# Building the first attention stacks with TensorE selection matmuls instead of a trip through DRAM

### What is the reference?

```python
mod = (_silu(c) @ wmod).reshape(4, 6, 1, 128)
sa, ca, ga, sb, cb, gb = (mod[:, i] for i in range(6))
ga, gb = (sign * max(abs(g), 0.25) for g in (ga, gb))      # sign is +1 for g >= 0
h = layernorm(x) * (1 + ca) + sa
Q, K, V = (h @ W.T split into 16 heads of 8 for W in (W_Q, W_K, W_V))
Q, K = rope(Q), rope(K)                                     # x * cos + flip(x) * sin
attn = softmax(causal(Q @ K.T / sqrt(8)))
x = x + ga * ((attn @ V) @ W_O.T)
h = layernorm(x) * (1 + cb) + sb
p = softmax(h @ Wr); topv, topi = top_k(p, 2); topv /= sum(topv)
rank = cumsum(one_hot(topi)); kept where rank <= capacity
x = x + gb * sum over e of w_e * (gelu(h @ W1[e] + b1[e]) @ W2[e] + b2[e])
```

### What does the change do?

For groups 0 and 1 (slots 0 to 3 of each stack of batch 0) the rows of the stack are selected and placed by TensorE. A bf16 matrix of zeros and ones for each side, piece and slot is cut from the identity; the product of it with a piece, summed over the three pieces in PSUM, is one slot of a stack, and ScalarE or VectorE copies it there ("pick" and "lift" for slots 0 and 1 ahead of the groups, "spread" for slots 2 and 3 within group 0). Slots 4 to 7 still come from DRAM. The rotary and the subtractions of batch 0 are all on VectorE; those of its K side were on GpSimd. All stores are issued by SyncE. The layer norm and the projections of batch 1 move from the start into group 0, and its rotary, stores and stack loads to later slots of groups 0 to 2. GpSimd builds the constants after the first normalisation.

```diff
-    start = [("ln1", 0), ("ctr",), ("wtr",), ("silu_w",), ("norm1", 0), ("modt",), ("htr", 0), ("proj", 0, 1),
-             ("proj", 0, 0)]
-    start += turn(0) + [("stack", 0, 0), ("stack", 0, 1)] + [("bc", b) for b in range(B)]
-    start += [("vset",), ("v", 0), ("ln1", 1), ("norm1", 1), ("htr", 1), ("proj", 1, 0), ("proj", 1, 1)]
+    start = [("ln1", 0), ("ctr",), ("wtr",), ("silu_w",), ("norm1", 0), ("modt",), ("htr", 0), ("vset",),
+             ("proj", 0, 0), ("rope", 0, 0), ("high", 0, 0), ("store", 0, 0, 0), ("proj", 0, 1), ("v", 0), ("bc", 0),
+             ("rope", 0, 1), ("high", 0, 1), ("store", 0, 1, 0), ("bc", 1), ("pick", 0), ("rest", 0, 0), ("rest", 0, 1),
+             ("mid", 0, 0), ("store", 0, 0, 1), ("mid", 0, 1), ("store", 0, 1, 1), ("pick", 1),
+             ("low", 0, 0), ("store", 0, 0, 2), ("low", 0, 1), ("store", 0, 1, 2), ("bc", 2), ("bc", 3), ("pick", 2),
+             ("lift", 0), ("lift", 1), ("ln1", 1), ("stack", 0, 0), ("stack", 0, 1)]
     beside = {}
...
+    for n, it in zip((2, 3, 6, 7), [("spread", side, slot) for slot in range(PAIR, 2 * PAIR) for side in range(2)]):
+        put(0, n, it)
...
-        first = ((1, ("ln1", b)), (5, ("norm1", b)), (9, ("htr", b)), (13, ("proj", b, 0)), (17, ("proj", b, 1)))
-        for n, it in (first if b > 1 else ()) + ((76, ("v", b)),):
-            put(g, n, it)
-
-        for n, pair in zip((17, 23, 36, 25, 29, 42, 32, 47) if b > 1 else (0, 2, 12, 4, 7, 17, 10, 22),
+        at = (1, 5, 9, 13, 17) if b > 1 else (None, 1, 4, 9, 11)
+        for n, it in zip(at + (76,), (("ln1", b), ("norm1", b), ("htr", b), ("proj", b, 0), ("proj", b, 1), ("v", b))):
+            if n is not None:
+                put(g, n, it)
+
+        for n, pair in zip((17, 23, 36, 25, 29, 42, 32, 47) if b > 1 else (13, 16, 26, 18, 21, 31, 24, 36),
                            [t[i:i + 2] for i in range(0, len(t), 2)]):
             put(g, n, *pair)
-        put(g, 50 if b > 1 else 28, ("stack", b, 0), ("stack", b, 1))
+        put(g, 50 if b > 1 else 42, ("stack", b, 0), ("stack", b, 1))
...
+        def lift_ps(side, slot):
+
+            return ps[:, HALVES + PAIR * side + slot, :]
...
+            sp.wait_ge(half_done, 3)
+            sp.dma_start(halves[ROWT:P, :], halves[0:ROWT, :]).then_inc(half_ld, 16)
+
             for it in SCHEDULE:
-                if it[0] == "store" and it[1] + it[2]:
+                if it[0] == "store":
 
                     b, side, i = it[1:]
                     sp.wait_ge((high_done, mid_done, piece_done)[i][side], b + 1)
                     store_piece(sp, b, side, i)
-                elif it[0] == "store":
-                    continue
                 elif it[0] == "stack":
 
                     b, side = it[1:]
@@ -417,13 +429,11 @@
                     if b:
                         load_stack(sp, b, side, 0, SLOTS_H, stack_ld[b])
                     else:
-                        load_stack(sp, 0, side, 0, PAIR, head_ld)
-                    if (b, side) == (0, 0):
-                        sp.wait_ge(half_done, 3)
-                        sp.dma_start(halves[ROWT:P, :], halves[0:ROWT, :]).then_inc(half_ld, 16)
+                        load_stack(sp, 0, side, 2 * PAIR, SLOTS_H, stack_ld[0])
                     if (b, side) == (0, 1):
-                        for i in range(2):
-                            load_stack(sp, 0, i, PAIR, SLOTS_H, stack_ld[0])
+                        sp.wait_ge(lifted[1], PAIR)
+                        for slot in range(PAIR, 2 * PAIR):
+                            sp.wait_ge(freed(("spread", 1, slot)), reads(("spread", 1, slot)))
                         sp.wait_ge(ones_done, 1)
...
+            pool.memset(picks, 0.0).then_inc(picks_zero, 1)
...
+                        pool.wait_ge(xhat_done, NT)
                         constants()
-                elif it[0] == "rope" and it[1:] != (0, 0):
+                elif it[0] == "rope" and it[1]:
...
+                elif kind == "pick":
+                    i = it[1]
+                    if i == 0:
+                        pe.wait_ge(picks_done, 1)
+                    for side in range(2):
+                        pe.wait_ge((high_done, mid_done, piece_done)[i][side], 1)
+                        for slot in range(PAIR):
+                            last = nc.tensor.matmul(lift_ps(side, slot), picks[:, side, i, slot, :], piece[side][:, i, :],
+                                                    start=(i == 0), stop=(i == PIECES - 1))
+                            if i == PIECES - 1:
+                                last.then_inc(picked, 1)
+                elif kind == "spread":
+                    side, slot = it[1:]
+                    for i in range(PIECES):
+                        last = nc.tensor.matmul(to, picks[:, side, i, slot, :], piece[side][:, i, :],
+                                                start=(i == 0), stop=(i == PIECES - 1))
+                    last.then_inc(misc_full, 1)
...
-                        pe.wait_ge(head_ld, STACK_LD)
+                    if g == 0 and u < PAIR:
+                        for side in range(2):
+                            pe.wait_ge(lifted[side], u + 1)
                     elif g == 1 and u == 0:
+                        for slot in range(PAIR, 2 * PAIR):
+                            for side in range(2):
+                                read(("spread", side, slot))
+                    elif g == 2 and u == 0:
                         pe.wait_ge(stack_ld[0], STACK_LD)
...
+            act.wait_ge(ident_done, 1)
+            act.wait_ge(picks_zero, 1)
+            columns = ident[:, :].rearrange("p (a s d) -> p s a d", a=HALVES, d=DK)[:, 0:2 * PAIR]
+            for side in range(2):
+                for n, i in enumerate(PRODUCTS[side]):
+                    rows = picks[:, side, i].rearrange("p s (a r) -> p s a r", a=HALVES)
+                    last = nc.scalar.copy(rows[:, :, :, n * DK:(n + 1) * DK], columns)
+            last.then_inc(picks_done, 1)
...
+                elif kind == "lift":
+                    act.wait_ge(picked, it[1] + 1)
+                    nc.scalar.copy(stack_q[0][:, it[1], :], lift_ps(0, it[1])).then_inc(lifted[0], 1)
+                elif kind == "spread":
+                    side, slot = it[1:]
+                    nc.scalar.copy((stack_q, stack_k)[side][0][:, slot, :], full(it)).then_inc(freed(it), 1)
...
+                elif kind == "rope" and it[1] == 0:
+                    side = it[2]
+                    written(("proj", 0, side))
+                    link(nc.vector.tensor_tensor(rope_s[side][:, :], rope_s[side][:, :], sin_sb[:, :], ALU.mult))
+                    nc.vector.tensor_tensor(rope_c[side][:, :], rope_c[side][:, :], rope_s[side][:, :], ALU.add
+                                            ).then_inc(rope_done[side], 1)
+                elif kind == "rest" and it[1] == 0:
+                    side = it[2]
+                    dve.wait_ge(high_done[side], 1)
+                    nc.vector.tensor_tensor(rope_s[side][:, :], rope_c[side][:, :], piece[side][:, 0, :], ALU.subtract
+                                            ).then_inc(rest_done[side], 1)
+                elif kind == "low" and it[1] == 0:
+                    side = it[2]
+                    dve.wait_ge(mid_done[side], 1)
+                    nc.vector.tensor_tensor(piece[side][:, 2, :], rope_s[side][:, :], piece[side][:, 1, :], ALU.subtract
+                                            ).then_inc(piece_done[side], 1)
+                elif kind == "lift":
+                    dve.wait_ge(picked, PAIR + it[1] + 1)
+                    nc.vector.tensor_copy(stack_k[0][:, it[1], :], lift_ps(1, it[1])).then_inc(lifted[1], 1)
```

More of the change, by code:

```diff
@@ L150 @@
 SCHEDULE = schedule()
-IN_MISC = ("wtr", "ctr", "modt", "htr", "proj", "v", "bc", "b1tr", "mtr", "otr", "ontr", "oproj", "h2tr", "logit", "rank")
+IN_MISC = ("wtr", "ctr", "modt", "htr", "proj", "v", "bc", "b1tr", "mtr", "otr", "spread", "ontr", "oproj", "h2tr", "logit", "rank")
 MISC = {it: n for n, it in enumerate(it for it in SCHEDULE if it[0] in IN_MISC)}
@@ L303, in block_kernel @@
         b1_raw = flat[0:E * FC, at + 6 * D:at + 6 * D + P]
+        n = 2 * PIECES * 2 * PAIR * P // 2
+        picks = flat[:, at + 6 * D + P:at + 6 * D + P + n].bitcast(BF16).rearrange("p (x i s m) -> p x i s m", x=2, i=PIECES,
+                                                                               s=2 * PAIR)
         xs = [carve(i * SB * ROW, SB * ROW, ("p (b r) -> p b r", {"r": ROW})) for i in range(2)]
@@ L325, in block_kernel @@
         piece_st = [sem(f"piece_st{i}") for i in range(2)]
-        head_ld = sem("head_ld")
         stack_ld = [sem(f"stack_ld{b}") for b in range(B)]
@@ L335, in block_kernel @@
         out_st = sem("out_st")
+        picks_zero, picks_done, picked, lifted = sem("picks_zero"), sem("picks_done"), sem("picked"), [sem(f"lifted{i}") for i in range(2)]
```

(6 more changed lines are left out.)

### Where does the old version spend its time?

One profiled execution on the slowest core, in us unless ns is written; L12 is line 12 of the kernel. 1 busy time (PEld: TensorE's weight loads), 2 busy tenths in 40 slices (PEclk: granted clock), 3 DMA queues, 4 the chain that ended last, 5 costly groups with the idle time before them and its releaser, 6 DMA issues. The chain is left out here.

```text
span 371.7 us, 6745 instructions
## 1 busy us (share of the span) xinstructions
PE 261.1 (70%) x2526; PEld 164.7 (44%) x2526; DVE 224.3 (60%) x568; ACT 149.2 (40%) x217; POOL 161.6 (43%) x199
## 2 busy tenths in 40 slices
PE   2736438976888687988978988752179999999000
PEld 2213213422344334345444433332079999999000
DVE  5525966969576865976968583276345555531055
ACT  3042223743655536446755375511043333323050
POOL 5364900044701749351405351767201665667522
PEclk9979657988799988899998998965579999999655
DMA  5059777040549242557001004201340444311182
GB/s 183 0 178 171 184 187 104 3 131 2 151 121 136 68 131 78 145 127 120 4 3 37 24 4 142 82 7 38 95 129 2 134 128 144 126 58 40 42 242 85
DMA packets 38463, 35.18 MB, mean 95 GB/s; under 512 B 4379, under 2 KB 34692, under 8 KB 38432
## 3 DMA queue, kind: packets, MB, share of 16 engines
q1 hardware_dynamic: 33856, 24.91, 28.5%
q0 software_dynamic: 3712, 9.07, 7.5%
q10 hardware_dynamic: 864, 0.79, 0.7%
HBM read 18.06 MB, written 16.92 MB: 94 GB/s over the span
## 5 line engine op out<-in xcount | busy, mean ns | idle before, releaser
L942 ACT ACTIVATE probs<-ps 128x1024 f32<-128x1024 f32 x80 | 81.2, 1024 | 75.5 <-PE ps L680 72.0
L1091 DVE TENSOR_REDUCE mx<-ps 128x2 f32<-128x768 f32 (+1 forms) x96 | 79.1, 863 | 10.7 <-PE ps L680 9.9
L634 POOL DMA_INDIRECT back_dram<-probs,dst x40 | 41.8, 1045 | 45.6 <-DVE probs L1226 33.2
L779 PE MATMUL ps<-probs,v_sb 128*32 128x256 f32 (+3 forms) x512 | 52.4, 486 | 0.7 <-ACT probs L942 0.7
L680 PE MATMUL ps<-halves 64*128 64x128 bf16 (+2 forms) x640 | 52.2, 244 | 0.0
L626 POOL DMA_INDIRECT slot_dram<-h,slot x32 | 32.0, 999 | 37.8 <-DVE slot L1182 29.2
L672 PE MATMUL ps<-stack_q,stack_k 50*128 50x512 bf16 (+3 forms) x256 | 33.9, 325 | 14.1 <-DMA stack_q<-neg_t 7.4
L977 ACT ACTIVATE probs<-ps,b_t 128x640 f32<-128x640 f32 x32 | 25.4, 795 | 39.8 <-PE ps L852 38.9
L672 PE MATMUL ps<-stack_k,stack_q 48*128 48x512 bf16 (+3 forms) x256 | 34.3, 330 | 5.7 <-DVE mx L1091 2.9
L680 PEld LDWEIGHTS ps<-halves 64*128 64x128 bf16 x640 | 31.3, 103 | 15.7 <-issue 5.0
L866 PE MATMUL ps<-rope_s,probs 128*128 128x128 f32 x320 | 37.1, 275 | 0.2 <-ACT probs L977 0.2
(11 more groups left out here) (158 smaller groups left out, 423.2 us busy)
## 6 DMA issues: line engine op xcount, KB each, us to landing
piece_k<-piece SPq DMA_DIRECT2D x24, 128.0 KB, 2.4
slot_dram<-empty POOLq DMA_DIRECT2D x8, 330.0 KB, 3.8
probs<-slot_dram SPq DMA_DIRECT2D x8, 330.0 KB, 3.6
piece_q<-piece SPq DMA_DIRECT2D x18, 128.0 KB, 2.4
stack_q<-piece_q SPq DMA_DIRECT2D x6, 384.0 KB, 6.5
stack_k<-piece_k SPq DMA_DIRECT2D x6, 384.0 KB, 9.3
back_dram<-empty POOLq DMA_DIRECT2D x8, 256.0 KB, 3.6
rope_c<-in_L_ffn_W SPq DMA_DIRECT2D x8, 256.0 KB, 3.7
```

Source lines behind the costliest of these rows:

```text
L634: pool.indirect_dma_start(back_dram[:, :], bass.IndirectOffsetOnAxis(ap=dst[:, e, n:n + 1], axis=0), y_sb[e % 2][:, n, :], None, bounds_ch ...
L779: last = nc.tensor.matmul(ps_o[VW * j:VW * (j + 1), kc * P:S], v_sb[b % 2][:, kc, h, :], probs[:, g % 2, u, a, col:col + w], start=(kc == ...
L942: nc.scalar.activation(probs[:, g % 2, u, :, :], pair(it), ACT.Exp, scale=SCALE).then_inc(exp_done, 1)
L1091: last = nc.vector.tensor_reduce(mx[g % 2][:, :, j, tiles - 1], to[:, :, col:col + tiles * P], AX.X, ALU.max)
```

### How fast was the old version?

| | before |
|---|---|
| time, median of 3 runs | 378.51 us (377.45 to 378.56) |
| profiled execution, its own time | 373.56 us |
| its span, first to last instruction | 371.7 us |
| mean granted clock of TensorE | 0.851 |
| PE busy (matmul) | 261.1 us, 70% |
| DVE (VectorE) busy | 224.3 us, 60% |
| POOL (GpSimd) busy | 161.6 us, 43% |
| ACT (ScalarE) busy | 149.2 us, 40% |

### What was expected?

The prediction took a chain, not one engine, to bound the kernel around the change: batch 0's stack store, landing and reload. 7 us earlier, minus 4 of VectorE work, plus 4 of wait: about 7, 371.5 us from 378.51, range 367.0 to 376.0.

### Faster or slower?

The edit cost 2.4% of the run time.

The kernel became slower. Its median is 382.94 us (380.92 to 384.40, 4 runs) against 377.98 us (372.17 to 378.56, 4 runs), 5.0 us or 1.3% by the medians; the ratio is 1.0245, 95% interval 1.0168 to 1.0322. The ratio compares undisturbed runs alone and the medians all runs, which is why the two differ.

What follows compares the result with a forecast made beforehand.

Steps and rivals of the forecast that it cites:

- The first maximum starts near 28.5 us.: Start of group 0: without store, landing and reload, the first row maximum comes 7 us earlier than 35.42.
- About 4 us of VectorE work handed back and about 4 us of wait saved in group 0: Group 0: batch 1's normalisation and evacuations add about 4 us; stores behind the maxima's transfer save some 4 of 5.72.
- the sum: Whole kernel: 7 us earlier start, minus 4 of VectorE work, plus 4 of saved wait, about 7 us gained.
- Kept to the end because the later groups run as before.: Groups after group 0: they run as before, so the gain of about 7 us lasts to the end.
- The slower way that I named: SyncE's queue ahead of the maxima: delays them past 52.48 us, holds batch 1's stack back; 381 us, slower at 0.08.

### Why was the prediction wrong?

The forecast was 371.5 us, 7 us faster; measured were 382.94 us, about 5 us slower by the medians.

- **The main cause.** The load of the stacks of batch 1, 1.5 MB, was moved to a later place in the schedule, directly ahead of the transfer that carries the row maxima of group 1, so the maxima, ready at 53.2 us, were issued at 60.48 and took 10.1 us to land among the loads. TensorE waited 13.16 us ahead of that group's second pass, which started at 70.58 us in place of 63.66. With this load alone put behind that transfer, and all else of the change kept, the maxima were issued at 55.59, the wait was 1.04 us, the second pass started at 58.16, and the kernel took 373.75 us, 0.9864 of the kernel before (0.9743 to 0.9985).
- **"The first maximum starts near 28.5 us."** It started at 27.66, 7.8 us earlier than before. That fits the reading that the store and reload of the first stacks held the start. How much of it the selection on TensorE brought, and how much the normalisation and projections of batch 1 that left the start, no run separates.
- **About 4 us of VectorE work handed back and about 4 us of wait saved in group 0, so nothing lost there.** The wait ahead of group 0's second pass fell by 2.95 us, from 5.72 to 2.77, but the rest of the way from the first maximum to that pass grew by 6.2 us, from 11.34 to 17.55. So 3.3 us were lost where the sum had none, and the second pass was 4.5 us early and not 7. The stores of batch 1 did move behind the transfer of the maxima, as forecast. The sum left ScalarE out, and 2.3 of these us are there: the transposed maxima lay ready at 42.85 us, and ScalarE copied them out only at 45.19, behind its casts of batch 1's pieces, which waited for GpSimd's rotary and subtractions (on the chain of waits from 37.23 to 44.65 us). In the kernel before, this copy followed the transpose at once (44.40 and 44.44).
- **"Kept to the end because the later groups run as before."** This is the step that failed: the lead did not outlast group 1, which waited 13.16 us in place of 1.73. I followed the moved stores of batch 1 to see that they no longer stood ahead of group 0's maxima, and did not ask what they and the loads after them now stood ahead of. Group 1 went from 4.5 us early to 6.9 us late; at the first output copy the kernel was 8.6 us late, and at the last 9.9 (in the traces; 5.0 at the end by the medians of the runs).
- **The slower way that I named** was SyncE's queue delaying the maxima of group 0 past 52.48 us, holding back the stack of batch 1 too, and giving 381 us. The time is close, by luck: group 0's maxima were early, and its second pass started at 47.98. It was group 1's that came late, and the queue was only a part: with these maxima issued by ScalarE beside the loads, 2.2 us earlier, the second pass of group 1 started at 68.47 us, only 2.1 us earlier, and the kernel took 384.93 us. The transfer engines were over 90% busy with the loads from about 61 to 68 us, and with half of the bytes ahead of the maxima the wait was 7.19 us.
- The Trainium skill, "DMA: Bandwidth & Descriptors", section "Issuing engines are not separate DMA queues", says that transfers started by ScalarE, SyncE or GpSimd run on the same 16 transfer engines and interleave. The trace agrees: with the maxima of group 1 on ScalarE's queue, 18 of their 36 packets ran at 62 to 64 us, among 286 on SyncE's queue, and the last 9 at 66 to 68.

The later places of batch 1's rotary, stores and loads alone, put into the kernel before with none of the selection, already made it wait 9.60 us ahead of group 1's second pass and cost 2.7 us by the medians (ratio 1.0066, 1.0016 to 1.0116). With the load in two halves, each behind a transfer of maxima, the changed kernel took 370.40 us against 376.02 (ratio 0.9886, 0.9767 to 1.0005). Its lead over the kernel before, 5.6 us in the first two groups of the trace, shrank to 1.2 us by group 8; 4.0 of these 4.4 us fell in three stretches in which the same matmuls ran at a lower granted clock than in the kernel before (0.70, 0.83 and 0.87 against 0.78, 0.90 and 1.00). Why the clock differed is open.

### What carries over to other kernels?

When a change makes one stage earlier and moves a large transfer with it, look up for every small transfer on which an engine waits what is in flight when it is issued, in all the groups that follow and not only in the one that was to gain. Here a few kilobytes behind 1.5 MB took 10 us from issue to use; the same bytes ahead of it took under 2.6. Another engine's queue, beside the same loads, gained only 2.1 us: order by need, or cut the large transfer into parts that fit between the small ones.

### What was not expected of the hardware?

- The loads of the stacks kept the transfer engines over 90% busy and yet moved only about 155 GB/s (0.31 MB in each two microseconds from 61 to 65 us of the kernel after); the packets were about 1 KB each (316 packets for 0.31 MB).
- TensorE came back slow from its wait. These are the stretches of 60 to 75 us, first before, then after (busy time of PE, PEld, DVE, ACT, POOL, then granted clock, share of the transfer engines, GB/s):

```profile
60.00:75.00 15.00, 12.91 (x182) 6.39 (x178) 12.34 (x26) 8.96 (x11) 0.00 (x0) 1.00 0.17 24
```

```profile
60.00:75.00 15.00, 4.42 (x41) 1.74 (x41) 2.30 (x4) 2.05 (x2) 0.00 (x0) 0.56 0.66 101
```

Over this stretch, most of it the wait of 13.16 us, the granted clock was 0.56, near the lower of its two levels (1.2 and 2.4 GHz, here 0.50 and 1.00), against 1.00 before. From the start of the second pass to the output copy of group 0, both kernels ran 68 matmuls: 6.34 us of TensorE at 0.62 after (70.50 to 77.00) against 4.43 us at 1.00 before (63.60 to 68.40). The first matmuls of the second pass took 0.61 us a pair and not 0.39. The way itself is 6.3 us (70.58 to 76.91) against 4.7 (63.66 to 68.36), so the wait cost more than its length.
